# Reordering the head of a fused attention and FP4 feed-forward block, and moving its weight rounding to VectorE

**Profiler page.** The page is one execution under the profiler, slowest core; times in us unless marked ns, Lnnn a source line. Parts: engine busy times, 40 slices in busy tenths (PEclk is TensorE's granted clock), DMA queues, the critical chain, the costliest instruction groups (busy, mean ns, idle before and its releaser), DMA issues.

```text
span 292.2 us, 5157 instructions; the slowest of 8 cores (289.9 to 292.2 us)
## 1 busy us (share of the span) xinstructions
PE 271.9 (93%) x1873; PEld 252.8 (87%) x1873; DVE 223.9 (77%) x497; ACT 161.6 (55%) x344; POOL 145.3 (50%) x154
## 2 busy tenths in 40 slices
PE   6798988999879999999999999999999889999962
PEld 4687787899759898999999989999999889999952
DVE  0378799997786867699595885966578999899892
ACT  2335565654466757383946729537455455555443
POOL 3038977035222565938376481662374544554512
PEclk9999999999999999999999999999999999999998
DMA  4970010000000000000000000000000000000001
GB/s 113 273 236 0 0 39 14 23 17 21 2 1 0 12 0 0 3 9 2 9 1 2 27 2 17 10 3 27 3 10 17 20 18 20 18 18 31 29 18 56
DMA packets 9196, 8.21 MB, mean 28 GB/s; under 512 B 1553, under 2 KB 8914, under 8 KB 9170
## 3 DMA queue, kind: packets, MB, share of 16 engines
q1 hardware_dynamic: 8352, 7.87, 8.9%
q10 hardware_dynamic: 818, 0.00, 0.1%
HBM read 5.31 MB, written 2.10 MB: 25 GB/s over the span
## 4 chain that ended last, share of the span: by engine, by line
PE 56%; DVE 27%; ACT 6%; issue 4%; DMA 3%; POOL 3%; SPq 0%; DVEq 0%; ACTq 0%; POOLq 0%
PE psS L1231 10%; PE psS L1235 9%; PE psS L1232 9%; PE psO L1231 6%; PE psO L1235 6%; PE psO L1232 6%; DMA y_in<-in_L_attn_y_all 3%; DVE chunk_max L1104 3%; DVE pT_lo L994 2%; PE psA L1375 2%; PE psA L1424 2%; ACT probs L840 2%; DVE hamax L1015 2%; DVE ffn L1059 2%; POOL ffn L473 1%
## 5 line engine op out<-in xcount | busy, mean ns | idle before, releaser
L1231 PE MATMUL psO<-v_hi,pT_hi 128*128 128x256 f32 x136 | 39.5, 291 | 0.9 <-DVE pT_lo L994 0.7
L1235 PE MATMUL psO<-v_hi,pT_lo 128*128 128x256 f32 x136 | 38.4, 282 | 0.0
L1232 PE MATMUL psO<-v_lo,pT_hi 128*128 128x256 f32 x136 | 38.4, 282 | 0.0
L439 POOL TENSOR_TENSOR xq<-xq,xscale 128x256 f32<-128x256 f32 x16 | 10.2, 638 | 49.8 <-DVE xq L433 49.8
L840 ACT ACTIVATE probs<-psS,exp_bias 128x128 f32<-128x128 f32 (+15 forms) x16 | 18.7, 1170 | 27.9 <-DVE exp_bias L1116 27.9
L502 POOL TENSOR_TENSOR hq<-ffn,hscale 128x704 f32<-128x704 f32 x15 | 20.9, 1395 | 23.6 <-DVE ffn L484 22.7
L1231 PE MATMUL psS<-wgu_hi,xT_hi 128*128 128x352 f32 x96 | 32.0, 334 | 0.2 <-DVE xT_lo L1005 0.2
L1231 PE MATMUL psS<-yT_hi,qT_hi 128*128 128x512 f32 (+3 forms) x80 | 30.6, 383 | 1.5 <-DVE v_lo L999 0.8
L1232 PE MATMUL psS<-wgu_lo,xT_hi 128*128 128x352 f32 x96 | 31.0, 323 | 0.0
L1235 PE MATMUL psS<-wgu_hi,xT_lo 128*128 128x352 f32 x96 | 31.0, 323 | 0.0
L1235 PE MATMUL psS<-yT_hi,qT_lo 128*128 128x512 f32 (+3 forms) x80 | 28.9, 361 | 0.0
(11 more groups left out here) (219 smaller groups left out, 868.3 us busy)
## 6 DMA issues: line engine op xcount, KB each, us to landing
y_in<-in_L_attn_y_all SPq DMA_DIRECT2D x8, 256.0 KB, 7.5
out<-x SPq DMA_DIRECT2D x16, 128.0 KB, 1.7
hq<-in_L_ffn_w_down SPq DMA_DIRECT2D x1, 704.0 KB, 9.2
ffn<-in_L_ffn_w_gate SPq DMA_DIRECT2D x1, 640.0 KB, 6.7
ffn<-in_L_ffn_w_up SPq DMA_DIRECT2D x1, 640.0 KB, 9.8
hT_x<-hT SPq DMA_DIRECT2D x12, 32.0 KB, 1.8
probs<-in_L_attn_Wq SPq DMA_DIRECT2D x1, 256.0 KB, 3.8
probs<-in_L_attn_Wk SPq DMA_DIRECT2D x1, 256.0 KB, 5.2
```

Source lines behind the costliest of these rows:

```text
L439: eng.tensor_tensor(blocks(xq[:, m % X_SLOTS, :]), blocks(xq[:, m % X_SLOTS, :]), spread(xscale[:, m % 2, :], H // BLOCK), ALU.mult).then_ ...
L1231: pe.matmul(dst, a_hi, b_hi, start=first, stop=False)
L1232: pe.matmul(dst, a_hi, b_lo, start=False, stop=False)
L1235: return pe.matmul(dst, a_lo, b_hi, start=False, stop=last)
```

**Timings so far.**

| what | value |
|---|---|
| time, median of 3 | 295.87 us (295.78 to 296.94) |
| profiled execution's own time | 293.96 us |
| its span, slowest core | 292.2 us (cores 289.9 to 292.2) |
| PE busy | 271.9 us, 93% |
| VectorE (DVE) busy | 223.9 us, 77% |
| ScalarE (ACT) busy | 161.6 us, 55% |
| GpSimd (POOL) busy | 145.3 us, 50% |
| chain that ended last | PE 56%, DVE 27%, ACT 6%, issue 4%, DMA 3%, POOL 3% |

**Computes.**

```python
def fp4_quant_dequant(x):              # blocks of 16 along the last dim
    scale = max(max(abs(xb), axis=-1) / 6.0, 1e-12)
    xn = xb / scale
    return GRID[searchsorted(MID, abs(xn))] * sign(xn) * scale   # 0 .5 1 1.5 2 3 4 6

q = (x @ Wq + bq) / sqrt(256);  k = x @ Wk + bk;  v = x @ Wv + bv
x = layernorm(x + softmax(causal(q @ k.T)) @ v @ Wo + bo)
fp4_linear = lambda a, w: fp4_quant_dequant(a) @ fp4_quant_dequant(w).T
h = silu(fp4_linear(x, w_gate)) * fp4_linear(x, w_up)            # inner size 704
x = layernorm(x + fp4_linear(h, w_down))
```

**Patch.** In the head, PE makes the Wq and Wk product before it turns the first rows of y, and the second pair of y after Wv and the query bias. ScalarE spreads both biases early. The column products go to another bank and ahead of the projections, and Wv and Wo have a semaphore each. VectorE takes the maxima of FIRST later in the head; those of SECOND leave the head for slot 0, and those of DOWN go from slot 1 to the end of slot 4. The add and the round of FIRST, two GpSimd passes and a VectorE pass (magics) before, become two fused VectorE passes in slots 1 and 2; ScalarE's size of FIRST goes into slot 0; the inverse, size, add and round of DOWN come one to two slots later.

```diff
-SECOND_INVERSE_SLOT, SECOND_DIVIDE_SLOT, SECOND_SIZE_SLOT, SECOND_ADD_SLOT, SECOND_ROUND_SLOT = 0, 1, 3, 3, 4
-DOWN_MAX_SLOT, DOWN_DIVIDE_SLOT, DOWN_SIZE_SLOT, DOWN_ADD_SLOT, DOWN_ROUND_SLOT = 1, 3, 5, 5, 6
+FIRST_ADD_SLOT, FIRST_ROUND_SLOT = 1, 2
+SECOND_MAX_SLOT, SECOND_INVERSE_SLOT, SECOND_SIZE_SLOT, SECOND_ADD_SLOT, SECOND_ROUND_SLOT = 0, 1, 3, 3, 4
+DOWN_MAX_SLOT, DOWN_INVERSE_SLOT, DOWN_SIZE_SLOT, DOWN_ADD_SLOT, DOWN_ROUND_SLOT = 4, 5, 6, 6, 7
...
@@ GpSimd, weights(s)
                 if s == -1:
                     w_divided(pool, FIRST)
+                if s == SECOND_MAX_SLOT:
                     w_bounds(pool, SECOND)
-                    w_added_magic(pool, FIRST)
-                    residual(0)
-                    w_rounded_magic(pool, FIRST)
+                if s == SECOND_INVERSE_SLOT:
+                    w_divided(pool, SECOND)
+                if s == FIRST_ROUND_SLOT:
                     w_scaled(pool, FIRST)
...
@@ ScalarE, head
-            copy_work(*first_work[0])
-            copy_work(*first_work[1], psA)
             act.wait_ge(bias_loaded, 16 * 4)
             act.activation(raw_bq, raw_bq, ACT.Copy, scale=QSCALE).then_inc(attn_w_act, 1)
             act.wait_ge(stored[0], 16)
             spread_bias(raw_bkb, raw_bk)
+            spread_bias(raw_bvb, raw_bv)
             act.wait_ge(made, M_QK)
             act.activation(wqk_hi[:, :, :].rearrange("p k n -> p (k n)"), psS[:, 0:KH * H],
                            ACT.Copy).then_inc(attn_w_act, 1)
+            copy_work(*first_work[0])
             act.wait_ge(turned_w, T_V)
             act.activation(raw_vT, psS[:, 2 * ROWS:2 * ROWS + KH * H], ACT.Copy).then_inc(attn_w_act, 1)
-            spread_bias(raw_bvb, raw_bv)
+            copy_work(*first_work[1], psA)
...
-            size_of_w(FIRST)
@@ ScalarE, step(s), after the exponentials and the copy of the chunk work
+                if s == 0:
+                    size_of_w(FIRST)
@@ VectorE, head
-            rest_of_work(*first_work[0])
-            rest_of_work(*first_work[1], psA)
             dve.wait_ge(attn_w_act, B_QK_HI)
             dve.tensor_tensor(wqk_lo[...], psS[:, 0:KH * H], wqk_hi[...], ALU.subtract).then_inc(attn_w, 1)
+            rest_of_work(*first_work[0])
+            rest_of_work(*first_work[1], psA)
             dve.wait_ge(made, M_QBIAS)
             dve.tensor_copy(qbias[:, :], psS[:, 3 * ROWS:3 * ROWS + KH]).then_inc(attn_w, 1)
-            w_maxima(FIRST)
-            w_bounds(dve, FIRST)
-            w_inverse(FIRST)
             dve.wait_ge(made, M_COLUMNS)
...
+            w_maxima(FIRST)
             rest_of_work(*first_work[2])
             rest_of_work(*first_work[3], psB)
-            w_maxima(SECOND)
+            w_bounds(dve, FIRST)
+            w_inverse(FIRST)
             dve.wait_ge(attn_w_act, B_VO_HI)
             dve.tensor_tensor(wvo_lo[:, :, 0:H], ...)
             dve.wait_ge(made, M_VBIAS)
             dve.tensor_copy(vbias[:, :], psO[:, 0:H]).then_inc(attn_w, 1)
-            w_magics(dve, FIRST)
@@ VectorE, weights(s), after the bias of the exponentials
+                if s == SECOND_MAX_SLOT:
+                    w_maxima(SECOND)
                 if s == SECOND_INVERSE_SLOT:
                     w_inverse(SECOND)
+                if s == FIRST_ADD_SLOT:
+                    w_added_by_vector(FIRST)
+                if s == FIRST_ROUND_SLOT:
+                    w_rounded_by_vector(FIRST)
...
-                if s == DOWN_MAX_SLOT:
-                    w_maxima(DOWN)
@@ VectorE, step(s), near its end
-                if s == DOWN_DIVIDE_SLOT:
+                if s == DOWN_MAX_SLOT:
+                    w_maxima(DOWN)
+                if s == DOWN_INVERSE_SLOT:
                     w_inverse(DOWN)
@@ TensorE, head
             keep_awake(8)
-            do_work(*first_work[0])
-            keep_awake(4)
-            do_work(*first_work[1], bank=psA)
             ... (the product of Wq and Wk)
-            pe.wait_ge(vo_loaded, 16 * 2)
+            do_work(*first_work[0])
+            pe.wait_ge(v_loaded, 16)
             turn_w(2, raw_v).then_inc(turned_w, 1)
             ... (the query bias)
+            do_work(*first_work[1], bank=psA)
+            ... (the columns, into psO)
             pe.wait_ge(attn_w, A_QK)
             pe.wait_ge(yT_lo_set, work_count(*first_work[1]))
             do_work(*first_work[2])
             do_work(*first_work[3], bank=psB)
-            ... (the columns, into psS)
+            pe.wait_ge(o_loaded, 16)
             ... (the product of Wv and Wo)
```

More of the change, by code:

```diff
@@ L60 @@
 A_QK, A_QBIAS, A_SHIFT, A_COLUMN_HI, A_COLUMN, A_VO, A_VBIAS = range(1, 8)
-B_QT, B_BQ, B_BKB, B_QK_HI, B_VT, B_BVB, B_VO_HI = 1, 2, 4, 5, 6, 8, 9
+B_QT, B_BQ, B_BKB, B_BVB, B_QK_HI, B_VT, B_VO_HI = 1, 2, 4, 6, 7, 8, 9
 T_Q, T_K, T_V = 1, 2, 3
@@ L151, in program @@
         q_loaded, k_loaded = sem("q_loaded"), sem("k_loaded")
-        vo_loaded = sem("vo_loaded")
+        v_loaded, o_loaded = sem("v_loaded"), sem("o_loaded")
         bias_loaded = sem("bias_loaded")
@@ L162, in program @@
         w_size_set = [sem(f"w_size{n}") for n in range(3)]
-        w_magic = [sem(f"w_magic{n}") for n in range(3)]
         turned_ffn = sem("turned_ffn")
@@ L520, in w_divided @@
                               ALU.mult).then_inc(w_quant[n], 1)
[L522 to L532, removed]
         def w_scaled(eng, n):
@@ L551, in _ @@
             load(1)
-            sp.dma_start(blocks(raw_v, H), Wv.rearrange("(k p) n -> p k n", p=P)).then_inc(vo_loaded, 16)
-            sp.dma_start(blocks(raw_o, H), Wo.rearrange("(k p) n -> p k n", p=P)).then_inc(vo_loaded, 16)
+            sp.dma_start(blocks(raw_v, H), Wv.rearrange("(k p) n -> p k n", p=P)).then_inc(v_loaded, 16)
+            sp.dma_start(blocks(raw_o, H), Wo.rearrange("(k p) n -> p k n", p=P)).then_inc(o_loaded, 16)
             gu = blocks(raw_gu, H)
@@ L632, in weights @@
                     w_divided(pool, FIRST)
+                if s == SECOND_MAX_SLOT:
                     w_bounds(pool, SECOND)
-                    w_added_magic(pool, FIRST)
-                    residual(0)
-                    w_rounded_magic(pool, FIRST)
+                if s == SECOND_INVERSE_SLOT:
+                    w_divided(pool, SECOND)
+                if s == FIRST_ROUND_SLOT:
                     w_scaled(pool, FIRST)
+                if s == SECOND_ROUND_SLOT:
+                    w_scaled(pool, SECOND)
                 if s == DOWN_MAX_SLOT:
                     w_bounds(pool, DOWN)
-                if s == DOWN_DIVIDE_SLOT:
+                if s == DOWN_INVERSE_SLOT:
                     w_divided(pool, DOWN)
-                if s == SECOND_ROUND_SLOT:
-                    w_scaled(pool, SECOND)
                 if s == DOWN_ROUND_SLOT:
@@ L673, in step @@
                     xv_divided(pool, m)
-                if s == SECOND_DIVIDE_SLOT:
-                    w_divided(pool, SECOND)
                 if s % 2 == 1 and s // 2 + 1 < PAIRS:
@@ L691, in _ @@
             weights(-1)
+            residual(0)
             for s in range(SLOTS):
@@ L950, in _ @@
                               ALU.subtract).then_inc(attn_w, 1)
+            rest_of_work(*first_work[0])
+            rest_of_work(*first_work[1], psA)
             dve.wait_ge(made, M_QBIAS)
             dve.tensor_copy(qbias[:, :], psS[:, 3 * ROWS:3 * ROWS + KH]).then_inc(attn_w, 1)
-            w_maxima(FIRST)
-            w_bounds(dve, FIRST)
-            w_inverse(FIRST)
             dve.wait_ge(made, M_COLUMNS)
-            dve.tensor_copy(shift_b[:, :], psS[:, 3 * ROWS + KH:3 * ROWS + KH + 1]).then_inc(attn_w, 1)
-            column = blocks(psS[:, 3 * ROWS + KH + 1:3 * ROWS + 2 * KH + 1], 1)
+            dve.tensor_copy(shift_b[:, :], psO[:, 0:1]).then_inc(attn_w, 1)
+            column = blocks(psO[:, 1:1 + KH], 1)
             dve.wait_ge(consts_set, 13)
@@ L1335, in _ @@
             mm.then_inc(made, 1)
+            do_work(*first_work[1], bank=psA)
+            pe.wait_ge(attn_w_act, B_BKB)
+            for m in range(KH):
+                product(psO[:, 1 + m:2 + m], lambda k: block_of(raw_qT, k, m), lambda k: raw_bk[:, k:k + 1])
+            product(psO[:, 0:1], lambda k: spread_of(raw_bkb, k), lambda k: raw_bq[:, k:k + 1]).then_inc(made, 1)
             pe.wait_ge(attn_w, A_QK)
@@ L1353, in _ @@
             pe.wait_ge(consts_set, 13)
+            pe.wait_ge(attn_w, A_COLUMN)
             product(psO[:, 0:H], lambda k: spread_of(raw_bvb, k), lambda k: rows_of(raw_o, k),
```

**Effect.** The edit cost 1.4% of the run time.

The changed kernel takes 300.96 us (median of 4 runs, 297.8 to 303.4) against 296.01 us for the kernel before: slower, ratio 1.014 with a 95% interval of 1.009 to 1.019. The prediction had 297.4 us and a range up to 299.3 us. The ratio leaves out the slow execution of 303.4 us, and the profiled execution of before was one of its quicker ones (293.96 us against its median of 296), so the two profiled spans, 292.2 and 299.0 us, lie further apart than the medians.

What follows compares the result with a forecast made beforehand. The head was taken to wait for y, then VectorE to carry most of the chain from slot 0 to 7. Slots' 3.9 us less the head's 2.4 us gave 1.5 us more, 297.4 us; range 294.3 to 299.3 us.

Steps and rivals of the forecast that it cites:

- the likeliest case given: Whole kernel: slower by over 0.5%, chance 0.43, against 0.35 for within 0.5% and 0.22 for faster by over 0.5%.
- the 3.9 us forecast: Slots 0 to 7: the moved weight passes together add about 3.9 us to the path.
- a gain of 2.4 us: Head: products run while y is awaited or copied and SECOND's maxima leave; 2.4 us gained, not the full 2.8 us.
- slot 0, 1.3: Slot 0: entering maxima (1.5 us) and ScalarE's size of FIRST (1.37 us) overlap, costing about 1.3 us.
- slot 1, 0.7: Slot 1: maxima swapped for a fused pass (1.62 us) and an inverse (0.67 us), 0.7 us more.
- slot 2, 0.4: Slot 2: a fused pass set against a gap of 1.32 us, costing 0.4 us.
- slot 3, minus 0.6: Slot 3: an inverse is dropped, saving 0.6 us.
- slot 4, 1.5: Slot 4: maxima are gained, costing 1.5 us.
- slot 5, 0.6: Slot 5: loses an add that only filled the wait for ScalarE and gains an inverse, costing 0.6 us.
- while y is awaited: Head: the Wq and Wk product and the column products (1.25 us) run while y is awaited or copied.
- The passes that left GpSimd: Passes that GpSimd gives up: they were off the path.
- The other side: Slots 0 to 5: passes mostly fill waits for PE and ScalarE, only about 1 us of 3.9 us paid, 294.5 us.

**Why the prediction was wrong.**

The direction, slower, was the likeliest case given and it came; the time, 300.96 us, lies above 297.4 us and above the range to 299.3 us. The kernel is slower because the moved weight passes cost 3.7 us in the slots on every core, near the 3.9 us forecast, and the head gave nothing back. The step that failed is the head, with a gain of 2.4 us: it lost 0.5 to 1.2 us (4.2 us more by the ratio or 4.95 us by the medians, less the 3.7 us of the slots). The main cause of the excess is that PE's clock fell to half there on most cores, worth about 2 us (with fillers that held the clock the ratio to the kernel before was 1.007 instead of 1.014); a smaller one is that even at full clock the head would have gained about 1 us and not 2.4, by an estimate below.

**The cost in slots 0 to 7: near in sum, partly by luck.** The prediction added 3.9 us; the slots took 46.5 us instead of 42.8, on every core, and the same 46.5 us with the head in its old order. By slot, predicted and measured: slot 0, 1.3 and 1.1 us; slot 1, 0.7 and 0.6; slot 2, 0.4 and 0.1; slot 3, minus 0.6 and minus 0.6; slot 4, 1.5 and 1.1; slot 5, 0.6 and 0.6; slot 6, 0 and 0.8; slot 7, 0 and 0. The terms of slots 0 to 5 were 1.0 us too large together, and the 0.8 us of slot 6 that were missed made up for it. In slot 6 the divide (GpSimd, 2.60 us) and the size (ScalarE, 1.38 us) of DOWN, the third part of the weights, follow the inverse from the end of slot 5, and VectorE stood 1.02 us ahead of the add. With DOWN's old places put back slot 6 took 8.29 us again instead of 9.13. A term was too large where a pass first fills a wait: with FIRST's add of 1.6 us nearly left out, slot 1 fell by only 0.9 us, and VectorE then waited 0.48 us for ScalarE.

**The head, a gain of 2.4 us: the clock fell, and the path was less short than forecast.** At full clock the stretch from the first projection of the queries to the exponential bias of slot 0 (the VectorE pass that closes the head) went from 10.5 to 8.5 us, as seen on three cores of the changed kernel and on all eight once fillers held the clock. On the other five cores the granted clock fell from 1.00 to 0.50, and a projection matmul took 0.43 instead of 0.23 us. The slowest core lost 4.4 us to it: 1.9 us from the turn of Wv to the projections (5.4 us against 3.4 us at full clock) and 2.4 us from there to slot 0 (10.9 against 8.5 us). So the slowest core left the head at 28.7 us, against 25.5 us in the profiled execution of the kernel before. With 18 filler matmuls in the head no core's granted clock fell there in the profiled execution, and the kernel took 297.92 us, 1.007 of the kernel before instead of 1.014, although 2.0 us of fillers lay on the path.

The 2.0 us of that stretch are not all gain. From the turn of Wv to the projections it took 3.4 us at full clock, against at most 1.6 us before. The columns did run while y was copied, as the prediction had it, but the second pair of y (input tiles), turned behind Wv and the query bias now, holds the projections: its turn, copy and rest took 0.51, 0.60 and 0.69 us on the chain of the fastest core. So from the turn of Wv to the end of the head it is 11.9 us, against 12.1 us before. With the fall taken off (1.5 us on three cores, 2.7 and 4.4 us on the two worst) the head would have ended at 23.4 us in the mean and at 24.5 us on the slowest core, against 24.2 and 25.5 us: a gain of about 1 us, an estimate from one execution of each kernel.

**What let the clock fall.** The prediction timed each piece by its row of before and took the clock as given. The change put Wv's turn (four matmuls of 128 columns), eight products of one column, a pair of y (four of 128 columns) and twelve products of one column behind one another, and took four fillers out. On core 0 they filled 3.4 us, 11.4 to 14.8 us, with PE shown busy for 2.00 of 2.00 us from 10 to 14 us, and the clock was down to 0.50 by 16 us. On core 2 PE first waited 1.8 us for Wv, to 12.4 us, and the clock was down from 13.0 us on, when the first products of one column had only just begun (12.9 us). In the profiled execution of the kernel before, the wide products (eight of 256 columns) ended 1.4 us ahead of the projections, twelve of the narrow ones came behind these, and no core fell. The page "TensorE: Matmul & The Clock Gate" of the Trainium skill (Part 1, What's actually happening) says that the gate follows how busy the engine has lately been and has the two levels 1.2 and 2.4 GHz; the levels agree with the traces, 0.50 and 1.00. So a fall came behind a wait on core 2 and without a long one on core 0. Which of the two brings it on is open: that narrow products do is argued from core 0 and from the fillers, and no run took them alone away.

The old head is not safe either. With the weight passes moved and the head left in its old order, one core's clock was at 0.50 from 10 to 13 us, behind a wait of 2.24 us for y. In nine of the 14 executions of the kernel before that were timed beside the experiments, the slowest core had a mean granted clock of 0.985 to 0.990, against 0.996 in the profiled one; no trace shows where those cores lost it. So the two profiled heads may overstate what the change added.

**The wait for y was traded for one for Wv.** The prediction had PE's work run "while y is awaited". On the slowest cores PE then stood for Wv, which lands later (12.4 us on core 2; the second pair of y came at 11.1 us on the slowest core before). Turning the second pair ahead of that wait did not help: 300.01 us, ratio 1.014, with the low clock on seven cores. So the order of that wait was not the main cost.

**The passes that left GpSimd** were off the path, as predicted: the chain of the slowest core of the kernel before has no GpSimd pass up to 74 us. The maxima of SECOND, named as 1.5 us of the head's gain, were worth 0.7 us there: with only the weight passes moved, projections to slot 0 took 9.8 us instead of 10.5.

**The other side,** 294.5 us if most of the slots' cost filled waits, did not come: 3.7 of 3.9 us were paid.

**What to carry to other kernels.**

When a head is reordered, look at what PE does in each stretch as well as at when it does it: here the clock fell behind waits for loads and behind stretches of narrow products and transposes, the wide matmuls behind paid for it, and it showed as a spread between cores and a longer time for the same matmul (0.43 against 0.23 us). When a pass is moved to another slot, follow its whole chain through the other engines to its new reader, and charge an in-order engine for the pass less the wait that it already has there. In a kernel whose time is that of the slowest of eight cores, read the head of all eight cores; the mean of the cores lost 0.7 us in the profiled head here, the slowest 3.3 us.

**What the runs showed of the hardware.**

In slot 1 GpSimd's divide of SECOND took 3.85 us while VectorE's fused add of FIRST ran for 1.56 us beside it, and 2.60 us where that add was nearly left out: 1.25 us longer, close to the 1.40 us of overlap (33.65 to 35.05 us). The page "SBUF — State Buffer" of the Trainium skill (SBUF: two separate sides) says that the two engines share a pair of ports, and that where VectorE's instruction has two inputs in SBUF and GpSimd's reads SBUF, the one that starts first holds the pair for its whole instruction while the other waits; these two times agree with that. The granted clock reads 1.00 from 4 to 8 us on every core of both kernels, and the lengths do not bear that out: four fillers of 256 columns took 1.06 us at 5.0 us and 0.60 us at 9.0 us (core 2 of the kernel before). So the length of a known matmul is the better witness there. A second, short fall of the clock in slots 4 and 5 was seen on some cores of the changed kernel (core 0: 0.50 from 54 to 56 us) and cost nothing: slots 4 and 5 took 8.17 and 7.89 us within 0.03 us on cores with and without it.
